# Product of probabilities and values in 16-bit halves for half of the heads, and row weights at the head of an expert

### What is the reference?

```python
q, k, v = split(norm(x) @ wq + bq), split(ctx @ wk + bk), split(ctx @ wv + bv)
attn = softmax(q @ k.T / sqrt(dh) + neg) * group_prob
x = x + (attn @ v) @ wo + bo
top_w, top_i = top_k(softmax(norm(x) @ gate_w + gate_b), 2)
he = gelu(xe @ w1 + b1)            # xe: the rows of each expert, in slots
ye = he @ w2 + b2
x = x + sum over the two picks of top_w / sum(top_w) * ye[slot]
```

### What does the change do?

The odd units' probabilities are copied out of `ps_t` as a 16-bit high half, VectorE makes the low half (`probs_lo`), GpSimd makes high and low halves of v for the second half of the heads, and `probs_v` does three 16-bit products in place of one 32-bit product. Turning an even unit into `ps_t` now waits for `probs_lo` too. In the experts, the row weights are made at the head of an expert, from a word buffer of two slots that is loaded one expert earlier, and their results have three slots.

```diff
@@ gpsimd, end of one_step
+                if b.exists():
+                    pool.wait_ge(v32_done, b.n + 1)
+                    ...
+                    pool.tensor_copy(v_hi[:, b.par, :, :], v32[:, b.par, :, 1, :]).then_inc(v_hi_done, 1)
+                    pool.wait_ge(v_hi_done, b.n + 1)
+                    pool.tensor_tensor(v_lo[:, b.par, :, :], v32[:, b.par, :, 1, :], v_hi[:, b.par, :, :], ALU.subtract).then_inc(v_lo_done, 1)
@@ scalar, probs_copy
-                act.activation(pT[:, j % 2, :], ps_t[:, 0:UP], ACT.Copy).then_inc(pt_copied, 1)
+                act.activation(pT_hi[:, :] if j % 2 else pT[:, :], ps_t[:, 0:UP], ACT.Copy).then_inc(pt_copied, 1)
@@ tensor, probs_T
                 if after(u):
                     pe.wait_ge(pt_copied, u)
+                    if j % 2 == 0:
+                        pe.wait_ge(pt_lo_done, u // 2)
@@ tensor, probs_v
+                if j % 2:
+                    pe.wait_ge(pt_lo_done, (u + 1) // 2)
+                    pe.wait_ge(v_lo_done, bb.n + 1)
...
+                    if j % 2:
+                        ins = three(o, pT_hi[:, rows_n], pT_lo[:, rows_n], v_hi[:, bb.par, n, :], v_lo[:, bb.par, n, :],
+                                    n == 0, n == NJ - 1, True)
+                    else:
+                        ins = pe.matmul(o, pT[:, rows_n], v32[:, bb.par, n, c, :], start=(n == 0), stop=(n == NJ - 1),
+                                        skip_group_check=True)
@@ vector
+            def probs_lo(b, j):
+                ...
+                dve.wait_ge(pt_copied, u + 1)
+                if after(u - 1):
+                    dve.wait_ge(pv_done, u - 1)
+                dve.tensor_tensor(pT_lo[:, :], ps_t[:, 0:UP], pT_hi[:, :], ALU.subtract).then_inc(pt_lo_done, 1)
@@ vector, one_step, behind the gate logits
+                probs_lo(b, -1)
                 if b.exists():
                     least(b, 1)
@@ vector, one_step
                 if b.exists():
                     least(b, 3)
+                probs_lo(b, 1)
                 if a.exists():
                     dve.wait_ge(q_hi_done, a.n + 1)
@@ vector, one_expert
+                if more:
+                    weights_of_rows(e + 1)
                 for g in range(2):
...
-                    if more and g == 0:
-                        weights_of_rows(e + 1, 1 - par)
@@ sync, experts
-                sp.wait_ge(eww_done, e)
...
-                sp.dma_start(words[:, :, :], words_d[e]).then_inc(words_loaded, 16)
+                load_words(e + 1)
```

More of the change, by code:

```diff
@@ L51 @@
 NWORDS = 3
+NW_SLOTS = 3
 WS = 64.0
@@ L183, in moe_kernel @@
         v32 = sb("v32", [P, 2, NJ, DC, VW])
+        v_hi = sb("v_hi", [P, 2, NJ, VW], F16)
+        v_lo = sb("v_lo", [P, 2, NJ, VW], F16)
         mn = sb("mn", [P, 2, HC])
@@ L189, in moe_kernel @@
         rden = sb("rden", [P, 4, HC])
-        pT = sb("pT", [P, 2, UP])
+        pT = sb("pT", [P, UP])
+        pT_hi = sb("pT_hi", [P, UP], F16)
+        pT_lo = sb("pT_lo", [P, UP], F16)
         att = sb("att", [P, 2, TT, D])
@@ L220, in moe_kernel @@
         w2_lo = sb("w2_lo", [P, 2, FC, D], F16)
-        words = sb("words", [P, NST, NWORDS])
+        words = sb("words", [P, 2, NST, NWORDS])
         xg = xg_all[:, :].rearrange("p (j w) -> p j w", j=NST)
-        gidx = sb("gidx", [P, 2, NST], I32)
+        gidx = sb("gidx", [P, NW_SLOTS, NST], I32)
         xT = xT_all[:, :].rearrange("p (k q) -> p k q", k=4)
-        toki = sb("toki", [P, 2, NST], I32)
+        toki = sb("toki", [P, NW_SLOTS, NST], I32)
         ew = sb("ew", [P, 4, NST])
-        eww = sb("eww", [P, 2, NST])
+        eww = sb("eww", [P, NW_SLOTS, NST])
         b2in = sb("b2in", [P, D])
@@ L267, in moe_kernel @@
         q_done, q_hi_done, q_lo_done = sem("q_done"), sem("q_hi_done"), sem("q_lo_done")
-        v_done, v32_done = sem("v_done"), sem("v32_done")
+        v_done, v32_done, v_hi_done, v_lo_done = sem("v_done"), sem("v32_done"), sem("v_hi_done"), sem("v_lo_done")
         s_done, min_done, exp_done = sem("s_done"), sem("min_done"), sem("exp_done")
         sum_done, rden_done, mult_done = sem("sum_done"), sem("rden_done"), sem("mult_done")
-        pt_done, pt_copied = sem("pt_done"), sem("pt_copied")
+        pt_done, pt_copied, pt_lo_done = sem("pt_done"), sem("pt_copied"), sem("pt_lo_done")
         pv_done, norm_done = sem("pv_done"), sem("norm_done")
@@ L282, in moe_kernel @@
         slot_done, idx_done, tok_done = sem("slot_done"), sem("idx_done"), sem("tok_done")
-        words_loaded, w1_loaded, w2_loaded = sem("words_loaded"), sem("w1_loaded"), sem("w2_loaded")
+        words_loaded, w1_loaded, w2_loaded = [sem(f"words_loaded{i}") for i in range(2)], sem("w1_loaded"), sem("w2_loaded")
         w1h_done, w1l_done, w2h_done, w2l_done = sem("w1h_done"), sem("w1l_done"), sem("w2h_done"), sem("w2l_done")
@@ L408, in _, with load_words @@
                 sp.wait_ge(x1_stored[par], 16 * NB // 2)
+            def load_words(e):
+                if e < E:
+                    if after(e - 1):
+                        sp.wait_ge(eww_done, e - 1)
+                    sp.dma_start(words[:, e % 2, :, :], words_d[e]).then_inc(words_loaded[e % 2], 16)
             def load_rows(e, g):
@@ L418, in _ @@
                 if e == 0:
-                    sp.dma_start(words[:, :, :], words_d[0]).then_inc(words_loaded, 16)
+                    load_words(0)
+                    load_words(1)
                     for g in range(len(GROUPS)):
@@ L526, in one_step @@
                     pool.tensor_tensor(wrd[:, d.par, :, 0], wrd[:, d.par, :, 0], two_batches[:, :], ALU.add).then_inc(tok_done, 1)
+                if b.exists():
+                    pool.wait_ge(v32_done, b.n + 1)
+                    if after(UNITS * (b.n - 1)):
+                        pool.wait_ge(pv_done, UNITS * (b.n - 1))
+                    pool.tensor_copy(v_hi[:, b.par, :, :], v32[:, b.par, :, 1, :]).then_inc(v_hi_done, 1)
+                    pool.wait_ge(v_hi_done, b.n + 1)
+                    pool.tensor_tensor(v_lo[:, b.par, :, :], v32[:, b.par, :, 1, :], v_hi[:, b.par, :, :], ALU.subtract).then_inc(v_lo_done, 1)
             steps(pool, one_step)
@@ L535, in add_tile @@
                 pool.tensor_tensor(spare[:, j:j + 1], spare[:, NST:NST + 1], spare[:, NST + 1:NST + 2], ALU.add).then_inc(carried, 1)
-                pool.indirect_dma_start(out, bass.IndirectOffsetOnAxis(toki[0:n, par, j:j + 1], 0), y[0:n, i, :], None,
+                pool.indirect_dma_start(out, bass.IndirectOffsetOnAxis(toki[0:n, e % NW_SLOTS, j:j + 1], 0), y[0:n, i, :], None,
                                         compute_op=ALU.add).then_inc(added[i], 16)
@@ L546, in gather_rows @@
                         pool.indirect_dma_start(xg[:, j, :], None, token_rows,
-                                                bass.IndirectOffsetOnAxis(gidx[:, par, j:j + 1], 0)).then_inc(gathered[j], 16)
+                                                bass.IndirectOffsetOnAxis(gidx[:, e % NW_SLOTS, j:j + 1], 0)).then_inc(gathered[j], 16)
             def one_expert(e, par):
@@ L694, in y_out @@
                 act.activation(y[0:n, j % NY, :], z[0:n, j % NZ, :], ACT.Copy,
-                               scale=eww[0:n, par, j:j + 1]).then_inc(y_done, 1)
+                               scale=eww[0:n, e % NW_SLOTS, j:j + 1]).then_inc(y_done, 1)
             def high_w1(e, par):
@@ L732, in _, with three @@
         def _(pe):
[L733 to L737, removed]
+            def three(o, a_hi, a_lo, b_hi, b_lo, first, last, skip=False):
+                pe.matmul(o, a_hi, b_hi, start=first, stop=False, skip_group_check=skip)
+                pe.matmul(o, a_hi, b_lo, start=False, stop=False, skip_group_check=skip)
+                return pe.matmul(o, a_lo, b_hi, start=False, stop=last, skip_group_check=skip)
             pe.wait_ge(b_loaded, NBIAS)
@@ L792, in probs_v @@
                     o = ps_v[:, DH * H0[n]:DH * H0[n] + VW]
-                    ins = pe.matmul(o, pT[:, j % 2, P * n:P * n + P], v32[:, bb.par, n, c, :], start=(n == 0), stop=(n == NJ - 1),
-                                    skip_group_check=True)
+                    rows_n = slice(P * n, P * n + P)
+                    if j % 2:
[4 more added lines that the diff above has]
+                                        skip_group_check=True)
                 ins.then_inc(pv_done, 1)
@@ L1039, in inverses @@
                 dve.reciprocal(rden[:, j % 4, :], den[:, j % 2, :]).then_inc(rden_done, 1)
+            def probs_lo(b, j):
+                if not unit_batch(b, j).exists():
+                    return
+                u = unit(b, j)
+                dve.wait_ge(pt_copied, u + 1)
+                if after(u - 1):
+                    dve.wait_ge(pv_done, u - 1)
+                dve.tensor_tensor(pT_lo[:, :], ps_t[:, 0:UP], pT_hi[:, :], ALU.subtract).then_inc(pt_lo_done, 1)
             def normalise(b, j):
@@ L1083, in one_step @@
                         dve.wait_ge(pv_done, UNITS * (b.n - 1))
```

(23 more changed lines are left out.)

### What did one profiled run look like?

One profiled execution on the slowest core, in us unless ns is written; L12 is line 12 of the kernel. 1 busy time (PEld: TensorE's weight loads), 2 busy tenths in 40 slices (PEclk: granted clock), 3 DMA queues, 4 the chain that ended last, 5 costly groups with the idle time before them and its releaser, 6 DMA issues.

```text
span 2930.0 us, 73209 instructions
## 1 busy us (share of the span) xinstructions
PE 2809.9 (96%) x26626; PEld 2144.8 (73%) x26626; DVE 2071.8 (71%) x5461; ACT 1709.2 (58%) x4291; POOL 1799.9 (61%) x2188
## 2 busy tenths in 40 slices
PE   6999999999999999669999999999999999999998
PEld 5888888888888888546776767677676776767676
DVE  5888888888888888646657566665756666575664
ACT  5888888888888888524444444444444444444443
POOL 3666666666666666545655556565555656555564
PEclk9999999999999999889999999999999999999999
DMA  2443333333333333265666667686665666656562
GB/s 72 113 117 91 91 90 87 89 89 91 89 90 91 91 88 88 71 127 111 123 128 115 118 118 120 122 122 128 110 124 114 121 126 118 123 117 124 111 122 32
DMA packets 506300, 308.80 MB, mean 105 GB/s; under 512 B 354508, under 2 KB 454580, under 8 KB 505908
## 3 DMA queue, kind: packets, MB, share of 16 engines
q1 hardware_dynamic: 436820, 221.48, 32.3%
q0 software_dynamic: 69120, 82.62, 19.8%
HBM read 164.67 MB, written 76.02 MB: 82 GB/s over the span
## 4 chain that ended last, share of the span: by engine, by line
PE 53%; DVE 2%; issue 1%; ACT 1%; DMA 1%; POOL 1%; SPq 0%; ACTq 0%; POOLq 0%; DVEq 0%
PE ps_s L735 9%; PE ps_s L737 8%; PE ps_s L736 8%; PE ps_t L737 6%; PE ps_t L735 6%; PE ps_t L736 6%; PE ps_v L737 3%; PE ps_v L735 3%; PE ps_v L736 3%; ACT sb_g L684 1%; PE ps_c L737 1%; PE ps_c L736 1%; PE ps_c L735 1%; DVE sb_h_lo L1233 1%; DVE sb_z L1253 0%
## 5 line engine op out<-in xcount | busy, mean ns | idle before, releaser
L684 ACT ACTIVATE sb_g<-ps_s,sb_b1e 128x512 f32<-128x512 f32 (+1 forms) x768 | 458.7, 602 | 411.5 <-PE ps_s L737 331.7
L583 ACT ACTIVATE sb_xg<-ps_s,sb_mn 128x77 f32<-128x77 f32 x2048 | 469.3, 341 | 161.1 <-DVE sb_mn L1020 158.9
L735 PE MATMUL ps_s<-sb_xT,sb_w_hi 128*128 128x512 f16 (+1 forms) x1536 | 520.7, 339 | 42.0 <-DMA sb_xT<-sb_xg 25.1
L546 POOL DMA_INDIRECT sb_xg<-token_rows,sb_gidx x320 | 363.6, 1136 | 299.5 <-DVE sb_gidx L1214 211.7
L536 POOL DMA_INDIRECT out_x<-sb_y,sb_toki x320 | 507.4, 1585 | 63.4 <-issue 63.4
L736 PE MATMUL ps_s<-sb_xT,sb_w_hi 128*128 128x512 f16 (+1 forms) x1536 | 518.4, 338 | 0.0
L737 PE MATMUL ps_s<-sb_xT,sb_w_lo 128*128 128x512 f16 (+1 forms) x1536 | 518.4, 337 | 0.0
L1233 DVE TENSOR_TENSOR sb_h_lo<-sb_g,sb_h_hi 128x512 f16<-128x512 f32 (+1 forms) x768 | 460.9, 600 | 26.3
L694 ACT ACTIVATE sb_y<-sb_z,sb_eww 128x256 f32<-128x256 f32 x320 | 162.6, 508 | 536.9 <-DVE sb_z L1253 534.2
L460 POOL TENSOR_TENSOR sb_xg<-sb_xg,sb_gp 128x616 f32<-128x616 f32 x256 | 355.3, 1388 | 158.0 <-ACT sb_xg L583 153.3
L735 PE MATMUL ps_t<-sb_w_hi,sb_h_hi 128*128 128x256 f16 x1536 | 418.7, 273 | 0.0
(11 more groups left out here) (174 smaller groups left out, 6709.2 us busy)
## 6 DMA issues: line engine op xcount, KB each, us to landing
sb_w1st<-in_w SPq DMA_DIRECT2D x32, 1024.0 KB, 5.2
sb_w2st<-in_w SPq DMA_DIRECT2D x32, 1024.0 KB, 5.8
sb_xin<-in_x SPq DMA_DIRECT2D x64, 256.0 KB
sb_res<-in_x SPq DMA_DIRECT2D x64, 256.0 KB, 3.2
out_x<-sb_x SPq DMA_DIRECT2D x64, 256.0 KB, 3.2
token_rows<-sb_rows SPq DMA_DIRECT2D x64, 256.0 KB, 2.7
sb_kblk<-sb_kc SPq DMA_DIRECT2D x512, 9.6 KB, 1.9
sb_xg<-token_rows,sb_gidx POOLq DMA_INDIRECT x320, 4.3
```

What stands on the lines that cost most here:

```text
L546: pool.indirect_dma_start(xg[:, j, :], None, token_rows, bass.IndirectOffsetOnAxis(gidx[:, par, j:j + 1], 0)).then_inc(gathered[j], 16)
L583: ins = act.activation(ex[:, j % 2, SK * h:SK * h + SK], ps_s[:, h // HB, SK * (h % HB):SK * (h % HB) + SK], ACT.Exp, bias=mn[:, j % 2, h: ...
L684: act.activation(g32[:, f % 2, 0:n], up_bank(f)[:, 0:n], ACT.Gelu, bias=b1e[:, par, f:f + 1], scale=1.0 / WS).then_inc(gelu_done, 1)
L735: pe.matmul(o, a_hi, b_hi, start=first, stop=False)
```

### How fast was the old version?

| what | value |
| --- | --- |
| profiled execution, time | 2931.82 us |
| its span | 2930.0 us |
| TensorE busy | 2809.9 us (96%) |
| VectorE busy | 2071.8 us (71%) |
| ScalarE busy | 1709.2 us (58%) |
| GpSimd busy | 1799.9 us (61%) |
| 60 to 1100 us (attention), 1040 us: TensorE, VectorE, ScalarE, GpSimd busy | 1016.48, 874.93, 850.99, 708.88 us |
| 1240 to 2900 us (experts), 1660 us: TensorE, VectorE, ScalarE, GpSimd busy | 1618.19, 1050.98, 727.26, 968.58 us |
| granted clock of TensorE | 0.99 |

### What did the forecast say?

The prediction took the closed loop of scores, minimum on VectorE and exponential on ScalarE to bound attention, despite TensorE being nearly always busy. It summed 2932 + 26 (attention) - 6 (experts) = 2952 us, range 2905 to 2985.

### Did it help?

Run time went up by 1.5%.

The changed kernel takes 2976.97 us, the median of 4 runs (2976.07 to 2979.0), against 2931.89 us before: a ratio of 1.0154, 95% interval 1.0141 to 1.0166. It is slower by 45 us.

A forecast was written before the change was run, and what follows sets the result against it.

The forecast's parts named there:

- Fifteen 16-bit products take about 0.4 us in place of 1.2, 1.6 us a batch saved: Attention on TensorE: fifteen 16-bit products replace five 32-bit ones of 1.21 us, saving 0.8 us twice a batch.
- A subtraction over 640 columns takes about 0.8 us: Attention on VectorE, twice a batch: scaled from 0.68 us for 512 columns; net of overlap 0.75 us.
- The saving on TensorE is lost, because the softmax loop permits no more: Scores come 0.7 us sooner, but the first subtraction starts the minimum 0.15 to 0.2 us later; its exponential gates next scores.
- The second subtraction delays the low half of q and with it the turning of the attention rows: After the fourth unit's minimum: TensorE already waits 0.20 us for low q; turning and next batch come about 0.4 us later.
- Attention grows by 0.4 us a batch, 26 us: Attention stage: the later turning of the attention rows delays each next batch, over 64 batches +26 us.
- GpSimd's two small operations go into its idle time: Attention on GpSimd: the two small operations added there fit into its idle time; no cost was put on them.
- The experts gain 6 us: Expert stage: row weights leave the middle of the splits of h; 6 of TensorE's 14.2 us activation waits come back.
- a subtraction of 0.75 us on VectorE: Attention, twice a batch: about 0.8 us for 640 columns, taken as 0.75 us net of overlap.
- 0.2 us by which the scores come sooner: Attention, fourth unit: TensorE's second saving brings its scores forward about 0.2 us, as the loop before permits no more.

### Why was the prediction right in its direction and short in its size?

The forecast was 2952 us: 2932, plus 26 in attention, minus 6 in the experts. Measured were 2976.97 us.

The main cause of the slower time is work that the change puts on VectorE inside the loop that carries one batch into the next. With the two subtractions left out, and the operands of the small operations moved to PSUM so that they did not stand behind GpSimd, the kernel took 2891.3 us; with the subtractions back it took 2958.7 us, so they cost 67.4 us. With the operands back in SBUF, as in the change, it took 2977.0 us: small VectorE operations then stand behind a GpSimd product (the stall), which adds 18.3 us. TensorE's lighter products and the rest of the attention change return 25.8 us and the experts' part 13.2 us (2930.35 - 2917.15). These are differences between neighbouring kernels of one row, so they add up to the measured time by construction: 2930.35 - 13.2 - 25.8 + 67.4 + 18.3 = 2977.05 us. Taken in another order the single terms would differ: without the subtractions the stall was worth 29.3 us.

Point by point:

- *Fifteen 16-bit products take about 0.4 us in place of 1.2, 1.6 us a batch saved.* Right for the 16-bit products: 0.38 us in the trace after. The 1.2 us was too much: from the start of the five 32-bit products to the start of the next ones it was 1.05 us, so the saving is 1.34 us a batch, 86 us in 64 batches.
- *A subtraction over 640 columns takes about 0.8 us.* Right: 0.81 us.
- *The saving on TensorE is lost, because the softmax loop permits no more.* Right in its mechanism. TensorE's waits for the exponentials went from none to 51.4 us. Moving the first subtraction behind the minimum that it delayed, with the same work, took 27.3 us off and left 20.0 us of these waits. Even without the subtractions and without the stall, 23.6 us of them stayed, and of the 86 us saved on TensorE the attention part gained 25.8.
- *The second subtraction delays the low half of q and with it the turning of the attention rows.* It does: that wait went from 12.6 to 54.5 us. But to move it away alone gained 3 us. VectorE's own queue from the fourth minimum to the next batch's first one was as long, 6.49 us against 6.50 with no idle time in it, and 41.1 us of waiting for the low half of the attention rows appeared. With the small operations out of the way alone it was 6.14 us, and with both subtractions moved and the small operations out of the way 5.41. The prediction followed one path there and two bound.
- *Attention grows by 0.4 us a batch, 26 us.* This is the step that failed: attention grew by 2976.97 - 2917.15 = 59.8 us. It failed in two parts. First, the delay by the subtractions was mis-sized. With the stall taken away attention was still 2958.7 - 2917.15 = 41.5 us longer. From the first addition of slot numbers to the last, 63 batches on, it was (1283.2 - 104.6) / 63 = 18.71 us a batch against (1241.8 - 98.1) / 63 = 18.15 before, 0.56 us more, which makes 35 us; the other 6.5 us lie ahead of the first such addition. The prediction's own terms, a subtraction of 0.75 us on VectorE less 0.2 us by which the scores come sooner, give 0.55 and not 0.4. That this is near the 0.56 measured is in part luck, since the subtraction to which it was charged gained only 3 us when it was moved alone. Second, the stall had no term: it adds 18.3 us.
- *GpSimd's two small operations go into its idle time.* GpSimd did have the time, but the two engines are not independent, and the prediction put at nothing what a later VectorE costs beside GpSimd. Before the change, GpSimd's product with the group probabilities started 0.05 us behind the end of VectorE's last small operation. In the changed kernel one small operation a batch starts behind the product's start and stands until the product ends, 1.35 us for 0.15 us of work. With the positions and slot numbers in PSUM these operations took 0.15 to 0.16 us again and the kernel 18.3 us less.
- *The experts gain 6 us.* Too small, which offset a part of the miss: 13.2 us when this part was changed alone, 9.6 to 10 us of it between the first and the last activation. The wait for the activation fell by 4 us; where the others come from the traces do not say plainly.

The Trainium skill, "SBUF — State Buffer", section "Who interferes with whom", says that a VectorE instruction with two inputs in SBUF contends with a GpSimd instruction that reads SBUF, and calls the port pair that they share an exclusive lock. For the slot numbers the runs agree: the end of the stretched operation is within 0.02 us of the end of the product (608.44 and 608.42), and with one input in PSUM it takes 157 ns on average. The capacity test has a single input in SBUF and was stretched in 13 of 47 batches all the same; it too was short with that input in PSUM (162 ns), and no run changes it alone.

### What carries over to other kernels?

Before work is moved to an engine with idle time, follow the loop that repeats through all engines and ask on which link the new operation sits: two subtractions of 0.8 us on VectorE cost 67.4 us in 64 batches, while 1.34 us a batch off TensorE brought at most 25.8 us, though TensorE was 98% busy in that stage. Then order the new work behind whatever another engine waits for, and expect a second path of nearly the same length: clearing the small operations from GpSimd's product, moving the second subtraction and moving the first gained 18, 3 and 27 us alone and 71 together, and with all three the kernel was 25 us faster than before the change. Last, list the small VectorE operations with operands in SBUF, those with a single input too, that end shortly before a long GpSimd operation starts; a small delay on VectorE can push a 0.15 us operation behind a 1.4 us one.

### What did the runs show of the hardware?

- The stall shows as a long duration of the operation that stands, not as idle time: 1350 ns in the median for four columns. VectorE looked 74% busy, and 1.14 us a batch of that was standing.
- Which operation stands is a matter of 0.1 us. After the change it was the slot numbers in 34 of the 47 batches from 200 to 1100 us and the capacity test, with one SBUF input, in 13; without the subtractions it was the addition of slot numbers (median 1324 ns), and the slot numbers took 154 ns.
- A subtraction with one input in PSUM ran at full speed beside such a product: over 640 columns it took 0.82 us from 614.06, while GpSimd's product ran from 613.82 to 615.20 us.
- Three 16-bit products in a row cost about 0.076 us for 48 columns (0.38 us for fifteen), and one 32-bit product 0.21 us ((611.84 - 610.79) / 5, from the start of the 32-bit products to that of the next ones before the change), so here the split form was the cheaper one for TensorE even with three times the products.
